# Pairwise bilinear products: four units of W loaded packed and spread by matmuls, another order in tile 0, and other cuts of two tiles' stores

**Profile.** One profiled execution on the slowest core, in us unless ns is written; L12 is line 12 of the kernel. 1 busy time (PEld: TensorE's weight loads), 2 busy tenths in 40 slices (PEclk: granted clock), 3 DMA queues, 4 the chain that ended last, 5 costly groups with the idle time before them and its releaser, 6 DMA issues.

```text
span 252.6 us, 3900 instructions
## 1 busy us (share of the span) xinstructions
PE 210.9 (83%) x1308; PEld 168.9 (67%) x1308; DVE 171.6 (68%) x329; ACT 143.0 (57%) x236; POOL 185.3 (73%) x163
## 2 busy tenths in 40 slices
PE   6676998989898989999999999998989898994000
PEld 2553776868686868787777777786868686873000
DVE  4899985768586776767685867676768586786000
ACT  3897284566666566565665747575665666451000
POOL 5047479899897979797979797979798897747000
PEclk9889599999999999999999999999999999999555
DMA  6999649999989999999999999999999999999981
GB/s 250 334 415 336 252 196 362 412 416 412 415 343 398 369 422 450 422 432 415 410 437 418 431 416 427 423 419 424 421 424 420 415 440 424 418 433 419 412 340 45
DMA packets 14615, 97.68 MB, mean 387 GB/s; under 512 B 2053, under 2 KB 2821, under 8 KB 10757
## 3 DMA queue, kind: packets, MB, share of 16 engines
q1 hardware_dynamic: 14325, 97.15, 93.7%
q10 hardware_dynamic: 272, 0.31, 0.4%
HBM read 12.18 MB, written 85.20 MB: 386 GB/s over the span
## 4 chain that ended last, share of the span: by engine, by line
PE 49%; POOL 18%; ACT 9%; issue 8%; DMA 4%; DVE 3%; SPq 1%; POOLq 1%
PE slot L447 23%; PE slot L439 18%; POOL out_sb L220 11%; PE turned L431 8%; POOL x_parts L210 7%; ACT t_sb L283 6%; DMA out_sb<-in_L_rec_W_dram 2%; ACT W_stack L256 2%; DMA b_sb<-in_L_rec_b_dram 2%; DVE W_stack L350 1%; DVE out_sb L360 1%; SPq L171 1%; ACT x_stack L275 1%; POOLq L99 1%; ACT x_parts L267 0%
## 5 line engine op out<-in xcount | busy, mean ns | idle before, releaser
L360 DVE TENSOR_TENSOR out_sb<-slot,x_sb 128x544 f32<-128x544 f32 (+18 forms) x306 | 153.2, 555 | 55.0 <-PE slot L447 52.0
L220 POOL TENSOR_TENSOR out_sb<-t_sb,x_sb 128x672 f32<-128x672 f32 (+2 forms) x94 | 120.3, 1304 | 33.3 <-ACT t_sb L283 33.3
L447 PE MATMUL slot<-W_stack,x_stack 128*128 128x512 f32 (+15 forms) x560 | 141.7, 364 | 3.2 <-DVE W_stack L350 3.2
L431 PE MATMUL turned<-ident_r,x_parts 128*128 128x128 f32 x400 | 107.6, 339 | 14.1 <-POOL x_parts L210 6.4
L439 PE MATMUL slot<-bias_rows,ones 128*128 128x512 bf16 x336 | 114.3, 389 | 1.0 <-DVE out_sb L360 0.9
L447 PEld LDWEIGHTS slot<-W_stack,x_stack 128*128 128x128 f32 x560 | 98.3, 195 | 15.8 <-issue 3.2
L431 PEld LDWEIGHTS turned<-ident_r,x_parts 128*128 128x128 f32 x400 | 78.8, 201 | 21.8 <-ACT x_stack L275 16.2
L275 ACT ACTIVATE x_stack<-turned 128x512 fp32r<-128x512 f32 (+1 forms) x112 | 59.9, 550 | 56.8 <-PE turned L431 56.8
L210 POOL TENSOR_TENSOR x_parts<-x_sb,x_parts 128x448 fp32r<-128x448 f32 (+2 forms) x60 | 64.3, 1083 | 12.6 <-ACT x_parts L267 12.6
L283 ACT ACTIVATE t_sb<-slot 128x1024 f32<-128x1024 f32 x47 | 48.2, 1025 | 24.8 <-PE slot L447 23.0
L439 PEld LDWEIGHTS slot<-bias_rows,ones 128*128 128x128 bf16 x336 | 32.0, 97 | 20.3 <-DVE out_sb L360 1.6
(11 more groups left out here) (12 smaller groups left out, 3.6 us busy)
## 6 DMA issues: line engine op xcount, KB each, us to landing
out_dram<-out_sb SPq DMA_DIRECT2D x12, 2816.0 KB, 13.7
out_dram<-out_sb SPq DMA_DIRECT2D x12, 1504.0 KB, 13.7
out_dram<-out_sb SPq DMA_DIRECT2D x12, 880.0 KB, 15.6
x_sb<-in_r_x_dram SPq DMA_DIRECT2D x16, 416.0 KB, 12.2
out_dram<-out_sb SPq DMA_DIRECT2D x3, 1280.0 KB, 7.9
out_dram<-out_sb SPq DMA_DIRECT2D x4, 784.0 KB, 6.5
out_dram<-out_sb SPq DMA_DIRECT2D x4, 720.0 KB, 6.7
out_dram<-out_sb SPq DMA_DIRECT2D x4, 624.0 KB, 7.8
```

The costliest lines, as they stand in the source:

```text
L220: last = nc.gpsimd.tensor_tensor(out_sb[t % 2][:, a:a + w], t_sb[n % 2][:, at:at + w], x_sb[t % RING][:, i + 1:F, :].rearrange("p f d -> p ...
L360: last = nc.vector.tensor_tensor(out_sb[t % 2][:, a:a + w], slot[(t * NU + u) % SLOTS][:, at:at + w], x_sb[t % RING][:, i + 1:F, :].rearra ...
L431: done = nc.tensor.matmul(turned[j % T_BANKS][:, at:at + P], x_parts[t % 2][:, i, :, :].rearrange("p r d -> p (r d)"), ident_r[:, :], star ...
L447: done = nc.tensor.matmul(slot[(t * NU + u) % SLOTS][:, a:z], x_stack[t % 2][:, place[i] * P:(place[i] + 1) * P], W_stack[:, unit_at[u] + ...
```

**Starting point.**

| | us |
|---|---|
| median of 3 runs | 254.87 (254.53 to 255.18) |
| the profiled execution | 254.43 |
| its span, first to last instruction | 252.6 |

**Reference program.**

```python
v_i = x[:, i_idx, :]
v_j = x[:, j_idx, :]
t = jnp.einsum('bpd,ped->bpe', v_i, W) + b[None, :, :]
return t * v_j
```

**Change tried.**

- The W of units 4 to 7 (4096 columns, `SPREAD`) is no longer loaded four times over. It comes as two packed pieces of 128 x 512 (`W_packed`; the host lays four blocks of 512 columns over the four groups of 32 partitions). ScalarE rounds a piece (`pack_high`), VectorE subtracts (`pack_low`); both halves lie in the second `x_stack` until tile 1 needs it. PE then spreads a unit with four matmuls of 512 columns against 0/1 matrices (`pick`) into a PSUM slot, and ScalarE copies the slot to `W_stack` (`parts`). These four units have no `w_high` and no `w_low` any more.
- The rest of W comes in eight loads, one per step.
- Tile 0 has its own list of slot uses (`USES`) and its own order on PE, ScalarE, VectorE and GpSimd. In tile 0 GpSimd multiplies units 4 and 8 instead of 5 and 8.
- Tile 0 is stored in 17 pieces, and each of these waits only for the engine that multiplied its unit. Tile 3 is stored in five pieces (`THIRD`) instead of three, the last tile in three instead of nine.
- Tiles 1 to 15 keep their order of work.

```diff
+SPREAD = (4, 5, 6, 7)
-    FIRST_GPS = (5, 8)
+    FIRST_GPS = (4, 8)
+    USES = [("unit", 0), ("parts", 4), ("parts", 5), ("unit", 1), ("unit", 2), ("unit", 3), ("parts", 6), ("parts", 7),
+            ("unit", 4), ("unit", 5), ("unit", 6), ("unit", 7), ("unit", 8), ("unit", 9), ("unit", 10)]
-    W_LOADS = [(0, 1), (1, 2), (2, 4), (4, 6), (6, 9), (9, NW)]
-    LAST = [(2, 7, 12), (4, 5, 7), (4, 12, 14), (5, 4, 5), (5, 14, 15), (7, 2, 4), (9, 0, 2), (9, 15, 17), (10, 17, F - 1)]
-    FIRST = [(0, 8, 9), (0, 10, 11), (1, 7, 8), (1, 11, 12), (2, 9, 10)] + LAST[1:]
+    THIRD = [(2, 7, 12), (5, 4, 7), (5, 12, 15), (9, 0, 4), (10, 15, F - 1)]
+    SECOND = [(2, 7, 12), (4, 5, 7), (4, 12, 14), (5, 4, 5), (5, 14, 15), (7, 2, 4), (9, 0, 2), (9, 15, 17), (10, 17, F - 1)]
+    FIRST = [(0, 8, 9), (0, 10, 11), (1, 7, 8), (1, 11, 12), (2, 9, 10), (3, 6, 7), (3, 12, 13), (5, 4, 5), (5, 14, 15),
+             (4, 5, 6), (4, 13, 14), (7, 2, 4), (7, 15, 17), (9, 0, 1), (10, 18, F - 1), (8, 1, 2), (8, 17, 18)]
-        return FIRST if t == 0 else LAST if t in (1, 2, TILES - 1) else STORES
+        return FIRST if t == 0 else SECOND if t in (1, 2) else THIRD if t == 3 else STORES
...
             load_x(sp, 0)
             load_w(sp, 1)
+            load_pack(sp, 0)
             load_w(sp, 2)
-            load_x(sp, 1)
+            load_w(sp, 3)
...
+            load_w(sp, 4)
+            load_pack(sp, 1)
+            load_x(sp, 1)
+            for k in range(5, NW):
+                load_w(sp, k)
...
             x_low(1, 0)
+            pool.wait_ge(x_in[0], 16)
+            multiply(0, 4)
             x_low(1, 1)
             x_low(1, 2)
-            pool.wait_ge(x_in[0], 16)
-            multiply(0, 5)
             x_low(1, 3)
             multiply(0, 8)
...
+            def pack_high(j):
+                act.wait_ge(pack_in[j], 16)
+                nc.scalar.activation(pack(HIGH_AT, j), raw(j), ACT.Copy).then_inc(pack_high_done, 1)
+            def parts(u):
+                act.wait_ge(parts_out, SPREAD.index(u) + 1)
+                nc.scalar.activation(W_stack[:, unit_at[u]:unit_at[u] + unit_cols[u]],
+                                     slot[USES.index(("parts", u)) % SLOTS][:, :], ACT.Copy).then_inc(parts_in, 1)
...
+            def pack_low(j):
+                dve.wait_ge(pack_high_done, j + 1)
+                nc.vector.tensor_tensor(pack(LOW_AT, j), raw(j), pack(HIGH_AT, j).bitcast(fp32), ALU.subtract
+                                        ).then_inc(pack_low_done, 1)
```

More of the change, by code:

```diff
@@ L1 @@
+import numpy as np
 import concourse.bass as bass
@@ L125, in pairwise_bilinear_kernel @@
         x_in = [sem(f"x_in{n}") for n in range(RING)]
-        w_in = [sem(f"w_in{c}") for c in range(len(W_LOADS))]
+        w_in = [sem(f"w_in{k}") for k in range(NW)]
+        pack_in = [sem(f"pack_in{j}") for j in range(PACKS)]
+        pack_high_done = sem("pack_high_done")
+        pack_low_done = sem("pack_low_done")
+        pick_zero = sem("pick_zero")
+        pick_set = sem("pick_set")
+        parts_out = sem("parts_out")
+        parts_in = sem("parts_in")
         b_in = sem("b_in")
@@ new lines, in halves, with finish @@
+            def halves(u):
+                return [(lo, min(lo + BANK, unit_cols[u])) for lo in range(0, unit_cols[u], BANK)]
+            def finish(t, u):
+                pe.wait_ge(x_stacked, t * NT + max(turn_of[i] for i in UNITS[u][0]) + 1)
+                if t == 0 and u in SPREAD:
+                    pe.wait_ge(parts_in, SPREAD.index(u) + 1)
+                elif t == 0:
+                    pe.wait_ge(w_low_done, step_of[u] + 1)
+                for lo, hi in halves(u):
+                    done = products(t, u, lo, hi)
+                done.then_inc(filled, 1)
@@ new lines, in turns, with first @@
+            def turns(c):
+                t, c = divmod(c, NT)
+                for i in TURNS[c]:
+                    turn(t * (F - 1) + place[i])
+            def first(u):
+                free(use_of(0, u))
+                for lo, hi in halves(u):
+                    bias(0, u, lo, hi)
+            turns(0)
+            turns(1)
+            pe.wait_ge(ones_set, 3)
+            pe.wait_ge(bias_in, 3 * 16)
+            first(0)
+            pe.wait_ge(pick_zero, 2)
+            pe.wait_ge(pick_set, 1)
@@ new lines, in _ @@
+            parts(4)
+            finish(0, 0)
+            parts(5)
+            turns(2)
+            first(1)
+            finish(0, 1)
+            turns(3)
+            first(2)
+            finish(0, 2)
+            first(3)
+            finish(0, 3)
+            parts(6)
+            turns(4)
+            parts(7)
+            first(4)
+            finish(0, 4)
+            turns(5)
+            first(5)
+            finish(0, 5)
+            first(6)
+            finish(0, 6)
+            first(7)
@@ new lines, in _ @@
+            finish(0, 7)
+            turns(6)
+            first(8)
+            finish(0, 8)
+            first(9)
+            turns(NT)
+            finish(0, 9)
+            turns(NT + 1)
+            first(10)
+            turns(NT + 2)
+            finish(0, 10)
+            turns(NT + 3)
+            m = F - 1 + sum(len(fields) for fields in TURNS[:4])
+            for t in range(1, TILES):
+                for u in range(NU):
+                    todo = USUAL_TURNS[u]
+                    turn(m)
+                    free(use_of(t, u))
+                    bias(t, u, *halves(u)[0])
+                    turn(m + 1)
+                    for lo, hi in halves(u)[1:]:
+                        bias(t, u, lo, hi)
+                    for n in range(2, todo):
+                        turn(m + n)
+                    m += todo
+                    finish(t, u)
@@ L493 @@
+_INS = ['r_x', 'L0_rec_W', 'W_packed', 'L0_rec_b']
 def kernel(**inputs):
```

182 lines of the change are left out of this document (101 added, 81 removed).

**Outcome.** Faster: a run takes 1.6% less time than it did.

| | before | after |
|---|---|---|
| median, us | 254.70 (254.35 to 255.18, 4 runs) | 250.74 (248.88 to 251.32, 4 runs) |
| ratio, 95% interval | | 0.9837 (0.9813 to 0.9861) |
| profiled execution, us | 254.43 | 251.32 |
| its span, us | 252.6 | 249.4 |

The change gains 4.0 us in the medians and 3.2 in the spans of the two profiled executions; the profiled one of after is the slowest of its four. Predicted were 251.5, and 3.3.

A forecast was written before the change was run, and what follows sets the result against it. The stores' DMA queue sets the end, by its last hole plus what is left then. Hole 0.9 + lead 2.2 + fewer stores 0.2 = 3.3 us gave 251.1 profiled, 251.5 for the median; range 250.0 to 254.1.

The forecast's parts named there:

- lead: How much earlier the engines leave tile 0; taken as 2.2 us, each microsecond being one microsecond of the end.
- The saved bytes: 1.57 MB less W loaded, 3.7 us of queue time, before the hole; claimed worth nothing by itself.
- The step of 13.24 us: The engines' time per tile, 13.24 us, claimed to stay unchanged.
- no hole at 71 us and one at about 82: Signs in the DMA queue: tile 3's hole gone, a short one where tile 4's first store is issued.
- then tile 4's first coarse store is the next late one: After tile 3's five stores close its hole, tile 4's store sets the end at 251.7 against 252.6: 0.9 us.
- the prediction's sum over bytes: From tile 4's first store, 67.3 MB left at 404.5 GB/s take 166.4 us, giving an end of 251.7.
- the stores of the last tile: Last tile from nine stores to three: net gain 0.2 us, at most 0.75 us for six stores.
- from 11 to 14.4, as now: In tile 0, PE's clock at 1.2 GHz only from 11 to 14.4 us, as in the kernel before.
- No lead: Rival: tile 0 ends where it did, only hole and stores count, 1.1 us: 253.8; chance 0.20.
- The queue alone bounds: Rival: tile 4's store not late, saved bytes count in full, 5.2 us at most: 249.7; chance 0.12.
- PE as the bound of tile 0: Rival: clock at 1.2 GHz from 14.4 to 31.5, tile 1 starts at 37.2: 256.2; chance 0.10.
- the blocking which the prediction cited: VectorE and GpSimd share an SBUF port pair; 0.5 us added per meeting, an unlucky one costing up to half of 2.53.

The follow-up runs named there:

- fill_pe: Changed kernel with ten more matmuls on zeros in PE's idle time ahead of unit 0; median 248.64 us, ratio 0.9796.
- split3_alone2: Kernel before with one edit, tile 3 stored in five pieces; median 254.32 us beside 254.49, ratio 0.9986.
- split4_too: Changed kernel with tile 4 in five stores as well; median 250.19 us, ratio 0.9851.
- best4: best3 with tile 4 in five stores as well; median 248.38 us, ratio 0.9775.
- bytes_back: Changed kernel plus 1536 KiB of unread W loaded ahead of tile 0's stores, tile 1 waiting for them; median 249.86 us, ratio 0.9816.
- tile3_three: Changed kernel with tile 3 in three stores again; median 250.94 us, ratio 0.9861.
- parts_twice: Changed kernel with each spread matmul issued twice, sixteen more of 512 columns; median 253.43 us, ratio 0.9949.
- last_nine: Changed kernel with the last tile in nine stores again; median 250.54 us, ratio 0.9848.
- again: The changed kernel once more, unaltered; median 250.22 us (248.88 to 252.42, six runs), ratio 0.9851.
- best3: fill_pe plus unit 7 spread before the fifth turns, three zero matmuls and tile 1's first turns ahead of unit 9; median 248.62 us, ratio 0.977.

**Why the prediction came out, and where it was wrong.**

**What held.** The stores set the end, and a microsecond of lead is a microsecond of the end: over 4.6 us of lead the table's last column moves by 0.2. The saved bytes are worth nothing. The step of 13.24 us did not change. Tile 1's wait for GpSimd fell to 0.40. The packed subtraction took 0.69 (0.65 assumed), and spreading a unit 1.1 to 1.3 at 2.4 GHz in fill_pe (1.2 assumed). The signs that it named came too, no hole at 71 us and one at about 82, but the hole at 82 does not set the end.

**The step that failed** is "then tile 4's first coarse store is the next late one", with its 0.9 us. Alone the split gave 0.2 (split3_alone2), and closing tile 4's dip too gave nothing (split4_too, best4). The error was to take the mean share for the queue: a dip shows that most of the sixteen DMA engines are out of work, but the end comes with the slowest of them, and that one may be working through the dip. Windows of about a microsecond show how far a dip goes. Of the kernel before, tile 0's hole and tile 3's:

```profile
34.40:36.40 2.00, 2.00 (x15) 1.57 (x15) 1.48 (x4) 1.35 (x3) 2.00 (x3) 1.00 0.00 0
...
71.00:71.80 0.80, 0.80 (x9) 0.67 (x7) 0.80 (x2) 0.27 (x1) 0.80 (x2) 1.00 0.12 50
```

and of after, ahead of tile 1's first store and of tile 4's:

```profile
39.20:39.80 0.60, 0.57 (x4) 0.29 (x2) 0.60 (x2) 0.48 (x1) 0.60 (x1) 1.00 0.01 6
83.00:84.00 1.00, 1.00 (x9) 0.89 (x8) 0.72 (x2) 0.66 (x1) 1.00 (x2) 1.00 0.08 33
```

At 0.00 and 0.01 all sixteen stand; at 0.12 and 0.08 one or two work on, a share of 0.06 being one. In these two kernels the last hole with all standing is the one in or just behind tile 0; the prediction's sum over bytes should have been made from there too, and the later of the results taken. The share alone does not settle which hole counts. In bytes_back it fell no lower than 0.08 ahead of tile 1's first store (37.7 to 37.8 us, in windows of 0.1), and that store still had 210.3 us behind it; in after it fell to 0.04 ahead of tile 4's (83.4 to 83.6), and closing that dip gave nothing. What names the hole is the table and the closings. That the engine still at work in a dip is the one that ends last was not followed engine by engine, and stays an argument. The Trainium skill (DMA: Bandwidth & Descriptors, section "Two DMAs through the same engine are not ordered") says that nothing orders DMAs across the sixteen engines; the trace agrees as far as it goes, with a tail of 8.4 us at a share of 0.33 behind a queue that was full to 241 us.

**Why one split has two prices.** From tile 3's first coarse store to the end it is 180.6 us in tile3_three (69.98 to 250.6) and 181.1 before (71.46 to 252.6), which had six more stores at 0.5. The end is the latest that any hole allows. Before, tile 3's allowed 252.6 and tile 0's 252.5 (40.42 and the 212.1 of split3_alone2): nearly a tie, so closing one uncovers the other. After, tile 0's allows 249.4, and with three stores tile 3's would allow 250.6.

**The sum, re-measured on the two profiled executions.** The span fell by 3.2 us: 1.43 by the lead at tile 1's first store, and 1.8 at an equal issue of it (212.2 behind it before, 252.6 - 40.42, and 210.4 after). parts_twice shows that second part by itself: its store goes at 40.52, with no lead at all, and its end is 251.0. Of the 1.8, the stores of the last tile are 0.5 (predicted 0.2, bound 0.75). The 1.3 left belong to two things together, tile 3's split and tile 0's queue. The split without the rest of the change gave 0.1 (212.1 in split3_alone2, 252.3 - 40.22). The rest without the split gave the 0.5 of the stores and nothing more (211.7 in tile3_three). With the split and nine last stores in both, the rest is worth 1.2 (212.1 in split3_alone2, 210.9 in last_nine).

That 1.2 was not priced. It can be read from tile 0's queue: before, when it restarted at 36.4 us, tile 0's last three stores (3328 columns) and one load of x (832) were still ahead of tile 1's first store, 4160 x 512 B = 2.13 MB, or 5.3 us at 404.5 GB/s, so that by bytes tile 1's store stood at 41.7; after, nothing was ahead of it when the queue restarted, at 39.8. That is 1.9 us, against the 1.43 + 1.2 of lead and queue together; it is a count and was not tried, and which of the finer cut of tile 0's stores, their single waits and their earlier units moved them ahead stays open. So in this execution the split was put at 0.9 and gave 1.3, but only together with a change in tile 0's queue that the prediction did not know of; the lead was put 0.8 too high (2.2 for 1.43), and the stores 0.3 too low. The sum, 3.3 against 3.2, was right by cancelling.

**The lead** was 1.43 in the profiled execution, 2.8 in again (40.42 - 37.60) and 4.1 in fill_pe, around the predicted 2.2. The assumption that missed is the clock "from 11 to 14.4, as now". PE was idle 1.13, 0.34 and 1.18 us ahead of unit 0 and the lower clock then lasted from 8.2 to 15.1; unit 0's products came at 12.38 instead of 11.2 and unit 4's at 22.23 instead of 21.4. Idle time alone does not decide it: split4_too waited 1.54, 0.35 and 1.00 us there, and its clock fell only at 27.8. Of the eight profiled executions of changed kernels without the added zeros six have a low stretch between 8 and 15.5 us; of the three with them (fill_pe, best3, best4) none has. That agrees with the Trainium skill's rule (TensorE: Matmul & The Clock Gate, "Part 1: The HAM clock gate") that activity releases the slow state. The mean granted clock of the span points the same way in single executions, though not strictly: in again 0.964 went with 248.88 us and 0.945 with 252.42, but 0.949 with 250.15 and 0.952 with 251.81; in fill_pe 0.964 to 0.968 went with the five near 248.6 and 0.952 with 252.01.

Where the lead comes from is shown only in part. Before had a second low stretch, 24.6 to 31.5 us, and after has none there; no run separates what that gave from what the lighter VectorE gave, nor the spreading from the new order of tile 0.

**The rivals.** No lead (253.8): fell; parts_twice shows what it would have been, 252.89 in the profiled execution without a lead and 253.43 in the median. It lies under 253.8 as split, queue and stores together gave 1.8 at an equal issue, not the 1.1 of that rival. The queue alone bounds (249.7): fell as a mechanism by bytes_back, although again, with no bytes counted, came within 0.5 us of its time. PE as the bound of tile 0 (256.2): not in after, where the clock was 1.00 from 15 to 30 us; its mechanism is real, as the lower clock in split4_too at 27.8 to 38 shows, but the loss there left the end at 251.0, not over 252.6.

**What to carry to other kernels.**

A dip in the mean share of a store queue is not yet a hole that costs time: a dip to one or two of sixteen engines cost nothing at tile 4, and in bytes_back one as shallow stood where the end was set. Work out the end from every dip and take the latest, close the one that seems to set it, and measure from a store's issue to the end; closing one may only uncover the next. Bytes saved ahead of a hole that sets the end gave nothing here. Where a first tile's lead is worth one for one, look at TensorE's granted clock in it first: here ten matmuls of zeros in the waits went with a median 1.6 us lower, four tenths of what the whole change had gained.

**What was not expected of the hardware.**

What the clock does in the first 40 us goes with a spread of 3 us at the end: six runs of the changed kernel lay between 248.88 and 252.42, while of the fifteen of fill_pe, best3 and best4, which keep PE busy at the start, thirteen lay within 248.31 and 249.03 and two at 250.26 and 252.01. And one meeting of VectorE with GpSimd was dearer than assumed. VectorE's row of after, then GpSimd's:

```profile
19.10 1.26 DVE L413 TENSOR_TENSOR x_parts<-x_sb,x_parts 128x384 fp32r<-128x384 f32 x1
```

```profile
19.07 0.88 POOL L263 TENSOR_TENSOR x_parts<-x_sb,x_parts 128x320 fp32r<-128x320 f32 x1 [13.38 <-ACT x_parts L329]
```

And VectorE's same subtraction in the kernel before, with GpSimd idle:

```profile
10.97 0.56 DVE L345 TENSOR_TENSOR x_parts<-x_sb,x_parts 128x384 fp32r<-128x384 f32 x1 [0.33 <-ACT x_parts L267]
```

Alone it took 0.56. In after it took 1.26, with 0.85 us of GpSimd's instruction still to run; in again it took 1.00 with 0.59 to run, in fill_pe 0.86 with 0.45. It is over by 0.70, 0.44 and 0.30, each time 0.15 less than what was left of the other. That agrees with the blocking which the prediction cited from the Trainium skill (SBUF — State Buffer, "Who interferes with whom"), met for most of the other instruction, where 0.5 had been added. PE waited 0.65 us for this result, at 20.51, but as long in again and fill_pe (0.66 and 0.67), so that wait is not the price of the meeting.
